# First attention: value products on column quarters, scores on row halves, probability sums by a column of ones

**Profile.** The page is one execution under the profiler, slowest core; times in us unless marked ns, Lnnn a source line. Parts: engine busy times, 40 slices in busy tenths (PEclk is TensorE's granted clock), DMA queues, the critical chain, the costliest instruction groups (busy, mean ns, idle before and its releaser), DMA issues. The chain is left out here.

```text
span 1387.8 us, 22075 instructions
## 1 busy us (share of the span) xinstructions
PE 1244.5 (90%) x7804; PEld 1062.4 (77%) x7806; DVE 963.0 (69%) x2636; ACT 754.6 (54%) x1956; POOL 467.0 (34%) x599
## 2 busy tenths in 40 slices
PE   2699956899969999979998999999899599999998
PEld 1566634788857887769988988889898488888887
DVE  7599978344556777777887878888786644454544
ACT  1477724333328888757665676566665433333332
POOL 2211224222215545544354364353532122222221
PEclk8799977899989999999999999999999799999999
DMA  7000001122101100000010010000000233332221
GB/s 293 1 1 1 1 1 51 43 76 77 65 35 44 39 2 1 1 31 1 1 39 31 1 39 17 16 1 2 1 1 1 71 118 117 115 108 107 107 106 58
DMA packets 18941, 63.26 MB, mean 46 GB/s; under 512 B 2888, under 2 KB 4488, under 8 KB 17168
## 3 DMA queue, kind: packets, MB, share of 16 engines
q1 hardware_dynamic: 18832, 61.85, 12.5%
HBM read 60.63 MB, written 1.21 MB: 45 GB/s over the span
## 5 line engine op out<-in xcount | busy, mean ns | idle before, releaser
L1023 POOL TENSOR_TENSOR f_w_lo<-f_stage,f_w_hi 128x768 fp32r<-128x768 f32 x49 | 90.7, 1853 | 319.2 <-ACT f_w_hi L1049 319.2
L1503 POOL TENSOR_TENSOR ga_prob<-ga_prob,ga_rinv 128x128 f32<-128x128 f32 (+1 forms) x256 | 120.2, 506 | 178.1 <-DVE ga_rinv L1647 178.1
L1183 DVE TENSOR_TENSOR f_silu_weighted<-bank,f_wb 128x512 f32<-128x512 f32 x96 | 66.4, 692 | 136.2 <-ACT bank L1079 130.4
L84 PE MATMUL bank<-f_h_hi,f_w_hi 128*128 128x512 f32 x392 | 155.5, 397 | 0.0
L86 PE MATMUL bank<-f_h_hi,f_w_lo 128*128 128x512 f32 x392 | 155.5, 397 | 0.0
L85 PE MATMUL bank<-f_h_lo,f_w_hi 128*128 128x512 f32 x392 | 154.6, 394 | 0.0
L1087 ACT ACTIVATE f_act_hi<-bank 128x512 fp32r<-128x512 f32 x98 | 58.6, 598 | 162.2 <-DVE bank L1187 162.2
L1189 DVE TENSOR_TENSOR f_act_lo<-bank,f_act_hi 128x512 fp32r<-128x512 f32 x98 | 67.8, 691 | 72.3 <-ACT f_act_hi L1087 72.3
L1568 ACT ACTIVATE ga_prob<-ga_prob,ga_nmax 128x128 f32<-128x128 f32 (+1 forms) x256 | 112.6, 446 | 1.5 <-DVE ga_nmax L91 1.5
L84 PE MATMUL bank<-f_w_hi,f_act_hi 128*128 128x256 f32 x392 | 110.9, 283 | 2.7 <-DVE f_act_lo L1189 2.7
L86 PE MATMUL bank<-f_w_hi,f_act_lo 128*128 128x256 f32 x392 | 111.3, 284 | 0.0
(11 more groups left out here) (339 smaller groups left out, 3924.2 us busy)
## 6 DMA issues: line engine op xcount, KB each, us to landing
f_wb<-f_w_rows SPq DMA_DIRECT2D x40, 512.0 KB, 4.0
f_stage<-in_f_weights SPq DMA_DIRECT2D x49, 384.0 KB, 3.0
ga_stage_w<-in_ga_w SPq DMA_DIRECT2D x4, 1280.0 KB, 5.7
ga_stage_wo<-in_ga_wo SPq DMA_DIRECT2D x4, 1024.0 KB, 4.7
la_wo<-in_la_wo SPq DMA_DIRECT2D x1, 2048.0 KB, 15.8
x<-in_x SPq DMA_DIRECT2D x1, 1024.0 KB, 5.1
la_ctxT<-in_ctxT SPq DMA_DIRECT2D x1, 1024.0 KB, 6.9
qa_mask<-in_mask SPq DMA_DIRECT2D x1, 1024.0 KB, 10.6
```

Of the source, the lines that this page charges most:

```text
L84: pe.matmul(out, ah, bh, start=start, stop=False, skip_group_check=True)
L1023: pool.tensor_tensor(w_lo[j][:], stage[j][:], w_hi[j][:].bitcast(F32), ALU.subtract).then_inc(s_lo, 1)
L1183: dve.tensor_tensor(sgw[:], GATE[c][:], wb[r % NWB][:, c * CH:(c + 1) * CH], ALU.mult).then_inc(s_sgw, 1)
L1503: pool.tensor_tensor(prob[:, h, cols], prob[:, h, cols], rinv[:, h, t:t + 1].broadcast_to([P, cols.stop - cols.start]), ALU.mult).then_inc ...
```

**Timings so far.**

| | before |
|---|---|
| median of 3 runs | 1391.66 us |
| the profiled execution's own time | 1389.62 us |
| its span in the trace | 1387.8 us |
| mean granted clock of PE, of full speed | 0.958 |
| PE busy | 1244.5 us (90%) |
| DVE busy | 963.0 us (69%) |
| ACT busy | 754.6 us (54%) |
| POOL (GpSimd) busy | 467.0 us (34%) |
| the loop's steady part | about 65 to 188 us of the span |

**Reference program.**

```python
q = _w8a8_linear(x, wq, bq).reshape(B, N, H, D).transpose(0, 2, 1, 3)   # B=4, N=L=256, H=16, D=16
k = (cond @ wk.T + bk).reshape(B, L, H, D).transpose(0, 2, 1, 3)
v = (cond @ wv.T + bv).reshape(B, L, H, D).transpose(0, 2, 1, 3)
scores = jnp.einsum('bhnd,bhld->bhnl', q, k) * inv_sqrt_d + mask[:, None]
attn = jax.nn.softmax(scores, axis=-1)
o = jnp.einsum('bhnl,bhld->bhnd', attn, v)
return _w8a8_linear(o.transpose(0, 2, 1, 3).reshape(B, N, C), wo, bo)
...
x = x + _L0_xattn_ref(_layernorm(x, axis=-1), ...)
x = x + _L0_ffn_ref(_layernorm(x, axis=-1), ...)
x = x + _L1_xattn_ref(_layernorm(x, axis=-1), ...)
x = x + _L1_ffn_ref(_layernorm(x, axis=-1), ...)
```

**Change tried.**

- Value products: one matmul for each head and half of the keys, with 32 output rows at the head's own quarter (`bank[2][32 * h:32 * h + 32, 0:S]`), in place of 128 output rows and two heads' columns. The four output copies of DVE become one of ACT.
- Column 16 of each head's value tile is set to one, so that the product also holds the sum of the probabilities; the exponentials have no accumulated sum, and DVE's reciprocal reads the sums from PSUM.
- Scores: each head takes its 64 rows of the turned queries and keys (256 columns, one bank for each head), where a zero-padded key tile of 128 rows and 512 columns was used.
- Queries and keys of one pair are turned into one bank, in fp32r, and copied by one operation: pair 0 by DVE, pair 1 by ACT. The scale by 1/sqrt(16) moves to the query weights' row factors and bias.
- POOL makes the low parts, and those of the first group in the preparing block. Turned probabilities move to banks 3 to 6; DVE copies those of pair 0, ACT those of pair 1.

```diff
+        def parts(pool, n):
+            wait_from_one(pool, s_T, 2 * n)
+            for t in range(2):
+                pool.tensor_copy(qd[:, t, :, 0:2, :], twice(q_grp[:, n, t, :])).then_inc(s_dh, 1)
+                pool.tensor_copy(kd[:, t, :, 0::2, :], twice(kv_grp[:, n, 0, t, :])).then_inc(s_dh, 1)
+            for t in range(2):
+                pool.wait_ge(s_dh, 4 * n + 2 * t + 2)
+                pool.tensor_tensor(qd[:, t, :, 2:4, :], twice(q_grp[:, n, t, :]), qd[:, t, :, 0:2, :].bitcast(F32),
+                                   ALU.subtract).then_inc(s_dl, 1)
+                pool.tensor_tensor(kd[:, t, :, 1::2, :], twice(kv_grp[:, n, 0, t, :]),
+                                   kd[:, t, :, 0::2, :].bitcast(F32), ALU.subtract).then_inc(s_dl, 1)
...
+                pool.memset(vp[:, :, :, HD0:HD0 + 1], 1.0).then_inc(s_end, 1)
...
-                query_bias(pool, range(0, 5), s_qb)
+                query_bias(pool, range(0, 2), s_qb)
+                pool.wait_ge(s_qb, 2)
+                pool.wait_ge(s_kvc, 2)
+                parts(pool, 0)
+                query_bias(pool, range(2, 4), s_qb)
...
 # the loop, POOL
+                values(pool, 0)
+                parts(pool, 1)
+                for n in range(1, GROUPS):
+                    parts(pool, n + 1)
+                    values(pool, n)
...
 # ScalarE
                 def turned(n):
-                    act.wait_ge(s_T, 2 * n + 1)
-                    act.activation(kT[0:64, :, 0, :], bank[0][0:64, :].rearrange("p (a n) -> p a n", a=2),
-                                   ACT.Copy).then_inc(s_Ta, 1)
                     act.wait_ge(s_T, 2 * n + 2)
-                    act.activation(qT[:].rearrange("p a n -> p (a n)"), bank[1][:], ACT.Copy,
-                                   scale=1.0 / math.sqrt(HD0)).then_inc(s_Ta, 1)
+                    act.activation(qkT[:, 1], pair_bank(1), ACT.Copy).then_inc(s_Ta, 1)
...
-                                           bias=nmax[:, u, j:j + 1], accum_out=rsum[:, u, j:j + 1]).then_inc(s_exp, 1)
+                                           bias=nmax[:, u, j:j + 1]).then_inc(s_exp, 1)
+                def outputs(n):
+                    act.wait_ge(s_o, n + 1)
+                    act.activation(oT[:], bank[2][:, 0:S], ACT.Copy).then_inc(s_oc, 1)
...
                 def step(cur, nxt, edge, renew):
+                    exps(nxt.n)
                     outputs(cur.n)
                     turned(nxt.n + 1)
                     probs_turned(nxt.n)
...
 # VectorE
-                def outputs(n):
-                    for h in range(HG0):
-                        if h % 2 == 0:
-                            dve.wait_ge(s_o, 2 * n + h // 2 + 1)
-                        r = slice(32 * h, 32 * h + 32)
-                        dve.tensor_copy(oT[r, :], bank[2 + h // 2][r, (h % 2) * S:(h % 2 + 1) * S]).then_inc(s_oc, 1)
...
+                def step(cur, nxt, edge, renew):
+                    maxima(nxt.n, nxt.outer)
+                    turned(nxt.n + 1)
+                    probs_turned(nxt.n)
+                    store(cur)
...
 # TensorE
-                        pe.matmul(bank[4 + u][:], qT[:, p, tokens(t)], kT[:, p].rearrange("p j n -> p (j n)"),
-                                  start=True, stop=True).then_inc(s_s, 1)
+                def scores(n):
+                    for p in range(2):
+                        pe.wait_ge(s_Ta if p else s_Tv, n + 1)
+                        if n:
+                            pe.wait_ge(s_pTv, 2 * n)
+                            pe.wait_ge(s_pTa, 2 * n - 1 + p)
+                        for t in range(2):
+                            for j in range(2):
+                                rows = slice(64 * j, 64 * j + 64)
+                                last = pe.matmul(bank[4 + 2 * p + j][:, t * S:(t + 1) * S], qkT[rows, p, 1, tokens(t)],
+                                                 qkT[rows, p, 0, :], start=True, stop=True)
+                        last.then_inc(s_s, 1)
...
                     for p in range(2):
-                        pe.wait_ge(s_pTa, 2 * n + p + 1)
-                        pe.wait_ge(s_pTv, 2 * n + p + 1)
+                        pe.wait_ge(s_pTa if p else s_pTv, 2 * n + 2)
                         for k in range(2):
-                            last = pe.matmul(bank[2 + p][:], vp[:, k].rearrange("p h d -> p (h d)"),
-                                             pT[:, k, 2 * p:2 * p + 2, :].rearrange("p h n -> p (h n)"),
-                                             start=k == 0, stop=k == 1)
-                        last.then_inc(s_o, 1)
+                            for h in (2 * p, 2 * p + 1):
+                                last = pe.matmul(bank[2][32 * h:32 * h + 32, 0:S], vp[:, k, h, :], pT[:, k, h, :],
+                                                 start=k == 0, stop=k == 1)
+                    last.then_inc(s_o, 1)
```

More of the change, by code:

```diff
@@ L248, in quantised_attention, with values @@
         s_mask = sem("mask_loaded")
+        qd, kd = sb("qd", [P, 2, HG0, 4, HD0], F32R), sb("kd", [P, 2, HG0, 4, HD0], F32R)
+        vp = sb("vp", [P, 2, HG0, 2 * HD0])
+        ident_r = sb("ident_r", [P, P], F32R)
+        s_dh, s_dl, s_v = sem("parts_hi_ready"), sem("parts_lo_ready"), sem("values_ready")
+        s_T, s_o = sem("qk_T_in_psum"), sem("oT_in_psum")
+        twice = lambda v: v.rearrange("p (h d) -> p h d", h=HG0).unsqueeze(2).broadcast_to([P, HG0, 2, HD0])
+        def parts(pool, n):
[9 more added lines that the diff above has]
+                                   kd[:, t, :, 0::2, :].bitcast(F32), ALU.subtract).then_inc(s_dl, 1)
+        def values(pool, n):
+            wait_from_one(pool, s_o, n)
+            for t in range(2):
+                pool.tensor_copy(vp[:, t, :, 0:HD0], kv_grp[:, n, 1, t, :].rearrange("p (h d) -> p h d", h=HG0)
+                                 ).then_inc(s_v, 1)
         half_banks = lambda t: bank[4 + t // 2 % 4][:, (t % 2) * D:(t % 2 + 1) * D]
@@ L280, in quantised_attention @@
             s_qb2 = sem("last_queries_ready")
+            s_ident, s_bq = sem("identity_rounded"), sem("query_bias_scaled")
             block = prep.enter_context(nc.Block())
@@ L303, in _ @@
                 pool.memset(kv_grp[:, GROUPS], 0.0).then_inc(s_end, 1)
+                pool.memset(vp[:], 0.0).then_inc(s_end, 1)
+                pool.wait_ge(s_end, 3)
+                pool.memset(vp[:, :, :, HD0:HD0 + 1], 1.0).then_inc(s_end, 1)
                 norm.gpsimd_rstd(pool)
@@ L311, in _ @@
                                        ALU.subtract).then_inc(s_lo, 1)
-                pool.wait_ge(s_bin, 16)
-                query_bias(pool, range(0, 5), s_qb)
+                pool.wait_ge(s_bq, 1)
+                query_bias(pool, range(0, 2), s_qb)
[3 more added lines that the diff above has]
+                query_bias(pool, range(2, 4), s_qb)
+                pool.wait_ge(s_dl, 4)
             @block.scalar
@@ L321, in _ @@
                     act.activation(c_hi[:, :, cols], ctxT[:, :, cols], ACT.Copy).then_inc(s_hi, 1)
+                act.wait_ge(env.s_const, 32)
+                act.activation(ident_r[:], env.ident[:], ACT.Copy).then_inc(s_ident, 1)
+                act.wait_ge(s_bin, 16)
+                act.activation(bias_rows[:, 0, :], bias_rows[:, 0, :], ACT.Copy, scale=1.0 / math.sqrt(HD0)).then_inc(s_bq, 1)
                 act.wait_ge(s_rows, 1)
-                act.activation(w_rows[:].rearrange("p w d -> p (w d)"), bank[0][:], ACT.Copy).then_inc(s_rowc, 1)
+                for w, scale in enumerate((1.0 / math.sqrt(HD0), 1.0)):
+                    act.activation(w_rows[:, w, :], bank[0][:, w * D:(w + 1) * D], ACT.Copy, scale=scale).then_inc(s_rowc, 1)
                 act.wait_ge(s_wTp, 1)
@@ L352, in _ @@
                                       ALU.add).then_inc(s_kvc, 1)
-                dve.wait_ge(s_rowc, 1)
+                dve.wait_ge(s_rowc, 2)
                 dve.wait_ge(xquant.ready, 1)
@@ L359, in _ @@
                 dve.wait_ge(s_qs, NT)
-                query_bias(dve, range(5, NT), s_qb2)
-                dve.wait_ge(s_qb, 5)
-                dve.wait_ge(s_qb2, NT - 5)
+                dve.wait_ge(s_bq, 1)
+                query_bias(dve, range(4, NT), s_qb2)
+                dve.wait_ge(s_qb, 4)
+                dve.wait_ge(s_qb2, NT - 4)
                 dve.wait_ge(s_kvc, NT)
                 dve.wait_ge(s_clamp, 1)
-                dve.wait_ge(s_end, 2)
+                dve.wait_ge(s_ident, 1)
+                dve.wait_ge(s_end, 4)
             @block.tensor
@@ L393, in _ @@
                 keys_values(range(4, NT))
-                pe.wait_ge(s_rowc, 1)
+                pe.wait_ge(s_rowc, 2)
                 pe.wait_ge(s_wT, 1)
@@ L406, in quantised_attention @@
             sl = lambda n, s, d=F32: env.sb(f"qa_{n}", s, d, loop)
[L409 to L412, removed]
+            qkT = sl("qkT", [P, 2, 2, S], F32R)
             prob = sl("prob", [P, 4, 2, S])
```

(131 more changed lines are left out.)

**Predicted.** With PE and DVE relieved, the serial ring was taken to hold a group at 6.0 us: 1.8 us over 15 steps is 27 us, plus about 4 us at the ends, 31 us in all, so 1360.5 us, between 1349 and 1376.

**Outcome.** Change in run time: -3.1%.

The changed kernel takes 1347.38 us, the median of 4 runs (1346.35 to 1348.68), against 1391.37 us before (4 runs, 1387.46 to 1392.12): a ratio of 0.9691, with a 95% interval of 0.968 to 0.9703. The profiled executions differ by less, 1389.62 against 1348.68 us, and their spans by 40.9 us: the one profiled before lies 1.75 us under its median, the one after 1.30 us over it.

The account below looks back on a forecast made before the run.

Parts of the forecast that it names:

- The mechanism: In the loop, the change takes work from both full engines, TensorE and VectorE, so a group falls from 7.82 us.
- the length of a group: Loop: a group takes 6.0 us instead of 7.82, which over 15 steps gives 27 us.
- the gain at the loop's ends: Loop's ends: an earlier first turn and a shorter last group give about 4 us more.
- the ring through ScalarE: Loop: scores, maxima, exponentials, turned probabilities and copies stay serial over shared banks; ScalarE some 5.4 us, wait about 0.6.
- both engines full and both relieved: Loop: of 123 us PE is busy 118.74, DVE 115.57; PE falls to about 6 us or less, DVE roughly 5.2.
- The bound: Value products on PE: products on different column quarters overlap, taking at least 1.7 us off PE a group.
- partly hidden: ScalarE's exponentials: eight accumulator reads are dropped, whose 0.18 us are only partly hidden.
- Low parts on POOL: Loop: DVE loses the low-part subtractions; POOL, mostly idle, has room for them and is not on the path.
- The way to the slower side: Loop: PE, no longer full, loses clock; six us of PE work become nine, kernel about 1410 us; slower 0.07.

**Why the prediction was right in direction and too small.**

The forecast was 1360.5 us, with a range of 1349 to 1376; measured were 1347.38 us, 44.0 us less than before and 1.6 us below the range. The mechanism was right; the step that failed is the size of two terms of the sum, the length of a group (6.0 us taken, 5.69 measured) and the gain at the loop's ends (4 us taken, 7.6 measured).

**The main cause of the gain.** A group of the loop takes 5.69 us instead of 7.82, because PE's and DVE's work in a group fell together, from 7.71 and 7.56 to 5.11 and 5.14 us. What holds a group now is the ring through ScalarE, 5.02 us of work and a wait of 0.67. Neither relief was enough alone. With the products on column quarters alone, and PE's new gap filled with two matmuls that nothing reads, to hold its clock, the kernel took 1387.68 us and a group still 7.82 us. With the whole change but each product over all 128 output rows, so that none ran beside another, it took 1380.23 us and a group 7.40 us. That step of the forecast, both engines full and both relieved, was right.

**Value products.** The forecast took at least 1.7 us off PE, by the latent attention's column halves (16 records in 1.95 us). Measured: 3.65 to 1.08 us, that is 2.57 us. The bound held. Whether the 0.87 us beyond it shortened a group was not measured: with all 128 output rows the products were 2.64 us longer and the group only 1.71 us, so by estimate some 0.9 us of their time is off the path. The Trainium skill, "TensorEngine Tiling (Array Packing)", section "Theoretical Speedup", gives up to four times for a small dimension of at most 32; the trace has 3.4 times.

**The size of a group: the first term that was mis-sized.** I took 6.0 us, as 5.4 us of ScalarE and a wait of 0.6 us. The wait is 0.67 us, but ScalarE's work is 5.02 us. I had read its work before as the period less its one large wait, 6.28 us; its busy time was 6.09, and the rest was a second wait, for the turned probabilities of a full PE:

```profile
118.03 0.60 ACT L486 ACTIVATE qa_pT<-bank 128x512 f32<-128x512 f32 x1 [0.19 <-PE bank L606]
```

From 6.28 to 5.02 us, by the starts of the operations in both traces, the accumulator reads gave 0.74 us, the copies of queries, keys and outputs 0.22, and the two probability copies 0.31, as they now run one behind the other; the forecast had 0.88 for all. The reads were "partly hidden", as it said: 0.74 of eight times 0.18 us count, and putting them back cost 0.74 us a group and 13.9 us of the kernel. So 15 steps gave 32.0 us where 27 were forecast.

**The ends of the loop: the second.** I gave them 4 us; they gave 7.6, of which 5.1 in the last group. From its first exponential to its value products 4.90 us pass instead of 7.28, and from their start to the last division 2.42 instead of 5.12, with no later group to run beside them. So more than a whole step's saving falls there; I had counted 15 steps for 16 groups and too little for the last. Together 39.6 us in the trace against 31; the rest, to 40.9 us of span and 44.0 of medians, lies outside the loop: 1.3 us in the spans, and 3.1 us by which the profiled executions differ from the medians.

**Low parts on POOL: right that POOL has room, but when they are made was left out.** The forecast counted them as DVE time only. Put back on DVE, behind the maxima as before the change, they made the kernel 47.5 us slower than the changed one (1394.89 us). At full clock, with two unread matmuls in PE's gap, 29.6 us of that remain: PE's turn of queries and keys waits for the low parts, which come behind the maxima, and the group is 1.56 us longer. The other 17.9 us are the clock. That the change had them made early, by another engine, was worth more than its forecast said; there the forecast was lucky.

**The way to the slower side**, PE losing its clock once it is no longer full, did not happen: the granted clock of the loop is 1.00. But two of the runs show it. With the low parts back on DVE, PE waited up to 2.5 us in a group and its clock was 0.77. The quarters alone made the kernel before 0.66% slower, with a wait of 2.58 us on PE in a group and the clock at 0.91; filling the gap with unread matmuls brought the clock to 1.00 and 10.5 us back. In the changed kernel the queries and keys are ready when the products end, and PE waits 0.44 us before the scores.

**What to carry to other kernels.**

Where two engines are both full, shorten both, and size the gain by the ring that remains, with each operation at its distance to the next, not by period less wait. Before taking work off TensorE, look at what it will wait for in its new gap: have the inputs of its next work made by an engine with room, early, or the clock can take back more than the work was worth. A pipeline's last group is a step too; count it.

**What was not expected of the hardware.**

- Two unread matmuls of 512 columns a group made a kernel faster: 1394.89 to 1377.01 us with the low parts on DVE, 1398.16 to 1387.68 us with the quarters alone. The granted clock went from 0.77 and 0.91 to 1.00. The waits of PE had been about 2.5 us, once a group. With the quarters alone the clock fell in every second group: the same 16 turned probabilities took 1.91 and 3.44 us in turn.
- Eight fp32 products with 32 output rows, on four column quarters, took 1.08 us; the same columns with 128 output rows 3.65 us.
- Reading out the sum after an exponential shows as 0.18 us and lengthens the distance of two exponentials by 0.09 us (0.74 us for eight).
